# Row of norms by block transpose and two DMAs, row sums taken with the additions, squares on ScalarE, in a two-layer graph kernel

**Profile.** The page is one execution under the profiler, slowest core; times in us unless marked ns, Lnnn a source line. Parts: engine busy times, 40 slices in busy tenths (PEclk is TensorE's granted clock), DMA queues, the critical chain, the costliest instruction groups (busy, mean ns, idle before and its releaser), DMA issues.

```text
span 1200.0 us, 20652 instructions
## 1 busy us (share of the span) xinstructions
PE 1182.4 (99%) x6178; PEld 1006.4 (84%) x6178; DVE 1088.8 (91%) x2981; ACT 703.0 (59%) x1450; POOL 740.4 (62%) x1568
## 2 busy tenths in 40 slices
PE   9999999999999999999999999999999999999995
PEld 8888888888888888888888888888888888888873
DVE  5489999999999999999999999999999999999986
ACT  6556556656556566556556556566556565556553
POOL 2456566566566666666665666665666665656656
PEclk9999999999999999999999999999999999999997
DMA  7112223222222222232232223222222222222111
GB/s 232 60 55 95 81 88 97 89 87 90 80 90 96 88 90 92 76 97 98 80 97 88 73 96 97 84 93 88 78 90 98 88 89 88 82 87 97 56 60 61
DMA packets 58142, 106.51 MB, mean 89 GB/s; under 512 B 6576, under 2 KB 6704, under 8 KB 58032
## 3 DMA queue, kind: packets, MB, share of 16 engines
q1 hardware_dynamic: 58032, 105.21, 26.9%
HBM read 71.63 MB, written 33.55 MB: 88 GB/s over the span
## 4 chain that ended last, share of the span: by engine, by line
PE 94%; POOL 2%; DMA 2%; issue 1%; DVE 1%; ACT 0%; SPq 0%; POOLq 0%; DVEq 0%
PE v_ps L376 29%; PE hu_ps L362 19%; PE s_ps L416 15%; PE hu_ps L366 12%; PE kv_ps L405 7%; PE l_ps L431 7%; PE s_ps L396 2%; PE s_ps L442 1%; PE s_ps L447 1%; DMA xt<-xt_dram 1%; DMA work<-w_grav_dram 1%; POOL rstd L1010 0%; POOL x L1017 0%; PE s_ps L350 0%; POOL rstd L1002 0%
## 5 line engine op out<-in xcount | busy, mean ns | idle before, releaser
L376 PE MATMUL v_ps<-vo_w,ht 128*128 128x512 f32 x1512 | 378.2, 399 | 0.0
L376 PEld LDWEIGHTS v_ps<-vo_w,ht 128*128 128x128 f32 x1512 | 274.7, 188 | 53.6
L362 PE MATMUL hu_ps<-ht,u_hi 128*128 128x512 f32 x1016 | 274.4, 392 | 0.0
L362 PEld LDWEIGHTS hu_ps<-ht,u_hi 128*128 128x128 f32 x1016 | 182.9, 189 | 31.3
L416 PEld LDWEIGHTS s_ps<-hu,ht 128*128 128x128 f32 x1512 | 198.0, 191 | 9.8
L416 PE MATMUL s_ps<-hu,ht 128*128 128x256 f32 x1512 | 201.0, 283 | 0.0
L581 ACT ACTIVATE hu<-hu_ps 128x512 fp32r<-128x512 f32 x248 | 148.0, 597 | 79.1 <-PE hu_ps L366 79.1
L366 PE MATMUL hu_ps<-ht,u_lo 128*128 128x512 f32 x635 | 186.1, 390 | 0.0
L964 POOL TENSOR_SCALAR var_eps<-moments 128x2 f32<-128x2 f32 (+1 forms) x122 | 28.0, 230 | 252.3 <-DVE moments L772 252.3
L680 DVE TENSOR_TENSOR hu<-hu_ps,hu 128x512 fp32r<-128x512 f32 x254 | 170.6, 672 | 3.5 <-ACT hu L557 3.1
L930 POOL TENSOR_TENSOR ht<-xt,ht 128x512 fp32r<-128x512 f32 x128 | 169.7, 1338 | 3.6 <-DVE hu L680 3.6
(11 more groups left out here) (168 smaller groups left out, 2021.3 us busy)
## 6 DMA issues: line engine op xcount, KB each, us to landing
xt<-xt_dram SPq DMA_DIRECT2D x128, 256.0 KB, 3.0
xn<-x_dram SPq DMA_DIRECT2D x128, 256.0 KB, 2.8
out_dram<-rows SPq DMA_DIRECT2D x128, 256.0 KB, 2.0
xt<-w_lang_dram SPq DMA_DIRECT2D x4, 256.0 KB, 3.7
work<-w_grav_dram SPq DMA_DIRECT2D x1, 1024.0 KB, 8.0
xn<-w_v_dram SPq DMA_DIRECT2D x1, 1024.0 KB, 10.2
rows<-w_ot_dram SPq DMA_DIRECT2D x1, 1024.0 KB, 12.4
bias<-bias_dram SPq DMA_DIRECT2D x1, 256.0 KB, 9.7
```

Source lines behind the costliest of these rows:

```text
L362: pe.matmul(ps[:, :], u_hi[:, kind, d, c, :], ht[:, 0, (m // C) % 2, d, :, :], start=(d == 0), stop=False)
L376: mm = pe.matmul(v_bank(m)[:, :], ht[:, a, (m // GROUP) % 2, c, m % GROUP, :], vo_w[:, b, c, :], start=(c == 0 and (a, b) == VALUE_PASSES[0]),
```

**Old kernel.**

| | value |
|---|---|
| median of 3 runs | 1200.72 us (1200.62 to 1202.19) |
| profiled execution, its own time | 1201.82 us |
| span of its trace | 1200.0 us |
| TensorE matmul busy | 1182.4 us (99%) |
| VectorE busy | 1088.8 us (91%) |
| ScalarE busy | 703.0 us (59%) |
| GpSimd busy | 740.4 us (62%) |
| mean granted clock of TensorE | 0.993 of full |
| DMA, mean over the span | 89 GB/s |

**Task.**

```python
def layer0(h):                       # per graph: h is N x D
    z_l, z_g, v = h @ W_lang.T, h @ W_grav.T, h @ W_V.T
    zn  = z_l / max(norm(z_l, axis=-1), EPS)
    A_l = max(zn @ zn.T, 0) * (1 - eye)
    d2  = max(sq + sq.T - 2 * z_g @ z_g.T, 0)        # sq = sum(z_g ** 2, -1)
    A_g = exp(-d2 / (2 * sigma ** 2)) * (1 - eye)
    K_l, K_g = row_stochastic(A_l * adj), row_stochastic(A_g * adj)
    K = w_l * K_l + (1 - w_l) * K_g                  # w_l = sigmoid(gate_logit)
    return (K @ v) @ W_O.T
x = layernorm(x + layer0(x))
x = layernorm(x + (adj * adj).T @ x + bias)
```

**Modification.** The row of norms: VectorE transposes the broadcast column in 32x32 blocks, a DMA writes four rows of 32 values to memory, and a second DMA reads the 128 values back into all partitions. The weighted edges of K_l are taken one slot later, from that tile. The sums for both layer norms come with the additions (`accum_out`). Layer 1 is aggregated from the centred rows, with the reciprocal deviation put into its weights (`w1s`). The sums of squares come from ScalarE. The chunk's high part is now that of x/2, its low part is that of x, made on VectorE, and three weights are doubled to match. GpSimd has no 128x512 instruction left in the slots. The tail keeps its old way. Cut to its core:

```diff
+        norm_dram = nc.dram_tensor("norm_scratch", [2, C, 32], F32, kind="Internal").ap()
...
+        W_SCALE = [2.0, 2.0, 2.0, 1.0]
...
+        LN1, LN2 = range(END - 2), range(END - 3)
...
             for m in range(B + 4):
-                load_ahead(m)
+                if m < END:
+                    sp.wait_ge(block_turned, m + 1)
+                    sp.dma_start(norm_dram[m % 2], norm_turned[0:P:32, m % 2, :]).then_inc(norm_out, 16)
+                if m < END - C and m % C == C - 1:
+                    load_chunk(m + 2 * C)
+                if m < END:
+                    sp.wait_ge(norm_out, 16 * (m + 1))
+                    if m >= 2:
+                        sp.wait_ge(edges_l, m - 1)
+                    sp.dma_start(norm_cols[:, m % 2, :], norm_dram[m % 2].rearrange("c n -> (c n)").partition_broadcast(P)).then_inc(norm_in, 16)
                 if m >= 4:
                     sp.wait_ge(y_set, m - 3)
                     sp.dma_start(out_d[m - 4], y[:, m % 2, :]).then_inc(y_free[m % 2], 16)
+                load_ahead(m)
...
             def aggregate(g):
+                weight = w1
                 pe.wait_ge(x1_lo, g + 1)
+                if g < END - 2:
+                    weight = w1s
+                    pe.wait_ge(w1s_lo, g + 1)
                 if g >= 1:
                     pe.wait_ge(res2_set, g)
                 for a, b in PASSES:
-                    mm = pe.matmul(l1_ps[:, :], w1[:, a, :], x1[:, b, g % 2, :],
+                    mm = pe.matmul(l1_ps[:, :], weight[:, a, :], x1[:, b, g % 2, :],
                                    start=(a, b) == PASSES[0], stop=(a, b) == PASSES[-1])
                 mm.then_inc(l1_mm, 1)
...
-                turn_onto(s[:, P:2 * P], down_tile(g)[:, :])
+                down = turn_onto(s[:, P:2 * P], down_tile(g)[:, :])
+                if g < END:
+                    down.then_inc(turned, 1)
+                    return
                 pe.wait_ge(norm_set, g + 1)
                 pe.transpose(s[:, 2 * P:3 * P], inv_norm[:, g % 2:g % 2 + 1].broadcast_to([P, P]),
                              ident[:, :]).then_inc(turned, 1)
...
-                    act.activation(w_split(0, k, e), w_raw[k][:, e, :], ACT.Copy).then_inc(w_hi, 1)
+                    act.activation(w_split(0, k, e), w_raw[k][:, e, :], ACT.Copy, scale=W_SCALE[k]).then_inc(w_hi, 1)
...
-                act.activation(hi, raw, ACT.Copy).then_inc(ht_hi, 1)
-
-            def double_lo(m):
-                _, (_, lo) = raw_chunk(m)
-                act.wait_ge(ht_lo, m + 1)
-                act.activation(lo, lo.bitcast(F32), ACT.Copy, scale=2.0).then_inc(ht_two, 1)
+                act.activation(hi, raw, ACT.Copy, scale=0.5).then_inc(ht_hi, 1)
...
             def distance_exp(g):
                 if g >= END:
                     act.wait_ge(edges_g, g)
-                act.wait_ge(edges_l, g + 1)
+                    act.wait_ge(edges_l, g + 1)
+                else:
+                    act.wait_ge(turned, g + 1)
                 act.wait_ge(bias_set, g + 1)
                 act.activation(gauss[:, :], s_bank(g)[:, P:2 * P], ACT.Exp, scale=inv_s2,
                                bias=exp_bias[:, g % 2:g % 2 + 1]).then_inc(gauss_exp, 1)
 
             def x1_high(g):
-                act.wait_ge(x1_set, g + 1)
+                act.wait_ge(x1_set, g - END + 3)
                 act.activation(x1[:, 0, g % 2, :], x1f[:, :], ACT.Copy).then_inc(x1_hi, 1)
+
+            def centred_high(g):
+                act.wait_ge(mean1_set, g + 1)
+                act.activation(x1[:, 0, g % 2, :], res1[:, :], ACT.Identity,
+                               bias=neg_mean[:, g % 2, 0:1]).then_inc(x1_hi, 1)
+
+            def square_1(g):
+                if g >= 2:
+                    act.wait_ge(square2_set, g - 1)
+                act.activation(x1f[:, :], res1[:, :], ACT.Square, bias=neg_mean[:, g % 2, 0:1],
+                               accum_out=squares[:, g % 2, 0:1]).then_inc(square1_set, 1)
+
+            def square_2(g):
+                act.wait_ge(mean2_set, g + 1)
+                act.wait_ge(square1_set, g + 2)
+                act.activation(x1f[:, :], res2[:, g % 2, :], ACT.Square, bias=neg_mean[:, (g + 1) % 2, 1:2],
+                               accum_out=squares[:, (g + 1) % 2, 1:2]).then_inc(square2_set, 1)
+
+            def w1s_high(g):
+                act.wait_ge(rstd_set, g + 1)
+                act.activation(w1s[:, 0, :], w1f[:, 1, :], ACT.Copy, scale=rstd[:, g % 2, 0:1]).then_inc(w1s_hi, 1)
...
             for m in range(END):
                 p_copy(m)
+                if m - 2 in LN1:
+                    centred_high(m - 2)
                 v_high(m)
+                if m - 2 in LN1:
+                    square_1(m - 2)
                 hu_high(m, 0)
                 lower(m)
                 if m >= 4:
                     y_out(m - 4)
-                for q in twice(m):
-                    double_lo(q)
-                split_next(m, 0)
                 hu_high(m, 1)
                 if m >= 1:
                     kt_high(m - 1)
+                distance_exp(m)
+                if m - 3 in LN2:
+                    square_2(m - 3)
+                split_next(m, 0)
                 split_next(m, 1)
-                distance_exp(m)
+                if m - 2 in LN1:
+                    w1s_high(m - 2)
                 split_next(m, 2)
                 split_next(m, 3)
-                if m >= 2:
-                    x1_high(m - 2)
...
-                    rest(w_split(1, k, e), w_raw[k][:, e, :], w_split(0, k, e)).then_inc(w_lo, 1)
+                    dve.scalar_tensor_tensor(w_split(1, k, e), w_raw[k][:, e, :], W_SCALE[k],
+                                             w_split(0, k, e).bitcast(F32), ALU.mult, ALU.subtract).then_inc(w_lo, 1)
+
+            def split_ht(m):
+                raw, (hi, lo) = raw_chunk(m)
+                dve.wait_ge(ht_hi, m + 1)
+                dve.scalar_tensor_tensor(lo, hi.bitcast(F32), -2.0, raw, ALU.mult, ALU.add).then_inc(ht_lo, 1)
...
+                if g in LN2:
+                    dve.scalar_tensor_tensor(res2[:, g % 2, :], l1_ps[:, :], 1.0, bias[:, :], ALU.mult, ALU.add,
+                                             accum_out=sums[:, (g + 1) % 2, 1:2]).then_inc(res2_set, 1)
+                    return
...
+            def turn_norm(g):
+                dve.wait_ge(norm_set, g + 1)
+                if g >= 2:
+                    dve.wait_ge(norm_out, 16 * (g - 1))
+                dve.transpose(norm_turned[:, g % 2, :], inv_norm[:, g % 2:g % 2 + 1].broadcast_to([P, 32])).then_inc(block_turned, 1)
+
+            def invert(g):
+                dve.wait_ge(deg_floor, g + 1)
+                dve.reciprocal(recip[:, g % 2, :], floored[:, g % 2, :]).then_inc(deg_recip, 1)
+
+            def l_edges_by_row(g):
+                dve.wait_ge(norm_in, 16 * (g + 1))
+                dve.tensor_tensor(norm_cols[:, g % 2, :], norm_cols[:, g % 2, :], mask[:, :], ALU.mult).then_inc(over_norm, 1)
+                dve.wait_ge(over_norm, g + 1)
+                dve.wait_ge(gauss_exp, g + 1)
+                dve.scalar_tensor_tensor(edges[:, g % 2, 0, :], s_bank(g)[:, 0:P], 0.0, norm_cols[:, g % 2, :],
+                                         ALU.max, ALU.mult, accum_out=degree[:, g % 2, 0:1]).then_inc(edges_l, 1)
...
             def add_x(g):
                 dve.wait_ge(kv_mm, g + 1)
-                if g >= 1:
-                    dve.wait_ge(x1_set, g)
+                if g - 1 in LN1:
+                    dve.wait_ge(x1_lo, g)
+                    dve.wait_ge(square1_set, g)
+                elif g >= 1:
+                    dve.wait_ge(x1_set, g - END + 2)
                 dve.wait_ge(xn_in[g % GROUP], 16 * (g // GROUP + 1))
+                if g in LN1:
+                    dve.scalar_tensor_tensor(res1[:, :], kv_ps[:, :], 1.0, xn[:, g % GROUP, :], ALU.mult, ALU.add,
+                                             accum_out=sums[:, g % 2, 0:1]).then_inc(res1_set, 1)
+                    return
                 dve.tensor_tensor(res1[:, :], kv_ps[:, :], xn[:, g % GROUP, :], ALU.add).then_inc(res1_set, 1)
+
+            def centred_low(g):
+                dve.wait_ge(x1_hi, g + 1)
+                dve.scalar_tensor_tensor(x1[:, 1, g % 2, :], res1[:, :], neg_mean[:, g % 2, 0:1],
+                                         x1[:, 0, g % 2, :].bitcast(F32), ALU.add, ALU.subtract).then_inc(x1_lo, 1)
+
+            def w1s_low(g):
+                dve.wait_ge(w1s_hi, g + 1)
+                dve.scalar_tensor_tensor(w1s[:, 1, :], w1f[:, 1, :], rstd[:, g % 2, 0:1],
+                                         w1s[:, 0, :].bitcast(F32), ALU.mult, ALU.subtract).then_inc(w1s_lo, 1)
...
             for m in range(END):
+                if m >= 2:
+                    add_x(m - 2)
+                if m >= 1:
+                    l_edges_by_row(m - 1)
+                if m >= 3:
+                    w1s_low(m - 3)
                 diagonals(m)
```

(164 more changed lines are left out.)

4 lines of the change are left out of this document (1 added, 3 removed).

**Effect.** New time over old: 0.9904, so faster.

The changed kernel takes 1189.85 us (median of 4 runs, 1188.8 to 1190.14), the kernel before 1201.34 us in the same comparison (1200.62 to 1202.19). The ratio is 0.9904, with a 95% interval of 0.9891 to 0.9916: 11.5 us less. The forecast was 1187.5 us in a range of 1184.5 to 1193. The times compare undisturbed executions only: of the run with GpSimd's order changed, a fourth execution took 2202.09 us at a granted clock of 0.834 and is left out.

The account below looks back on a forecast made before the run. The prediction took TensorE, whose matmuls follow without a gap in the 124 steady slots, as the bound. It summed 1200.7 - 13.6 (transposes removed) + 0.5 (tail) = 1187.6 us and predicted 1187.5 us, range 1184.5 to 1193.

Parts of the forecast that it names:

- The main cause: In the 124 steady slots, one TensorE transpose of 0.11 us fewer per slot saves 13.6 us if nothing makes TensorE wait.
- its new slot: VectorE's work in one steady slot after the change, summed to about 7.3 us.
- 1.21 us of idle time: VectorE's idle time in its slot before the change, taken as room for the added work.
- 0.7 us for each square: Estimated time of each of the two squares that ScalarE gains in the slot.
- the lowered score copy: ScalarE's copy, behind about 0.8 us of extra work, ends near 604.4, still in time for its transpose before 605.00.
- The two DMAs: The norm row's write and read take 4 to 5 us, hidden by about 5.5 us before use in the next slot.
- the other outcome that the forecast named: DMAs queued behind 256 KB loads take over 7 us, TensorE waits 0.3 us per slot: 1224 us; chance of slower 0.06.
- The step that failed: the tail: The tail keeps its TensorE work and costs 0.5 us more.
- the reason that the forecast gave: The tail starts with the last row of edges still open, for which 0.5 us was added.
- 1200.7 us: Time of the kernel before, from which the forecast subtracted its gain.

**Why the prediction was right, and where it lost 2 us.**

**The main cause.** The kernel is bound by TensorE in its 124 steady slots, where matmuls follow without a gap, and the change takes one 0.11 us transpose out of each. The forecast was 124 x 0.11 = 13.6 us. The 124 slots became 14.2 us shorter (1108.15 to 1093.93 us), and the kernel 11.5 us faster (1201.34 to 1189.85 us). With the transpose alone put back into the changed kernel, read by nobody, the time was 1205.0 us and the slot at least 8.96 us again; with the transpose left out of the kernel before, and no row made at all, it was 1188.1 us. Together they show that the gain is that instruction. The put-back transpose cost 15.8 us in the slots and not 13.6; the difference is not explained. The fall of VectorE's busy time from 1088.8 to 906.7 us and of GpSimd's from 740.4 to 511.5 us bought no time by itself: the kernel with the transpose put back had both, and was 3.5 us slower than the kernel before.

**VectorE.** The forecast summed its new slot to about 7.3 us of work. It is 621.50 us busy between 200 and 1000 us, which is 6.9 us per slot of 8.85, so that step held, with more room than forecast. Its 1.21 us of idle time before the change was that of a quiet slot, though: VectorE was busy for 751.93 of the 800 us, which leaves 0.54 us per slot of 8.96. And the forecast did not say that the new room is a condition. With the row alone moved, and the statistics, the normalisation and the large GpSimd subtraction left as they were, the kernel took 1299.8 us, and 1260.0 us with VectorE's order repaired; there VectorE had 8.6 us of work per slot, waited for GpSimd in it, and TensorE waited for x1 and K. So in the orders that were tried, the rest of the change is what keeps the moved row free of charge. Which of its parts is needed (sums instead of statistics, the reciprocal on VectorE, or no large GpSimd instruction) was not separated.

**ScalarE.** The forecast took 0.7 us for each square and let the lowered score copy end 5.4 us into the slot. The square takes 0.72 us and its accumulator read 0.20 us more; the copy ends 606.28 - 601.01 = 5.3 us into the slot, 0.6 us before its transpose. Right, with little to spare.

**The two DMAs.** Forecast at 4 to 5 us, hidden by 5.5 us. They take 1.55 us from the first issue to the second and 2.9 us from there to landing, 4.4 us together; the row is read 5.3 us after the block transpose. Over the whole run VectorE waited 7.4 us for them in 13 slots, and TensorE did not wait for K in the 124 slots. The second DMA never took more than 4.3 us to land, so the other outcome that the forecast named, a pair of over 7 us, was far off; the danger that the runs showed is the loop through VectorE and GpSimd. The Trainium skill, "DMA: Bandwidth & Descriptors", section "Anatomy of one DMA — SWDGE (gpsimd) path", puts most of a transfer's fixed time, about 2 us, into the confirmation at the target. The 512-byte write with its 1.55 us is somewhat below that, on another path of issue, and no run here shows how the time divides.

**The step that failed: the tail.** The forecast said that the tail (the last four graphs) would cost 0.5 us more, because the last row of edges is still open when it begins. It cost 2.2 us (45.17 to 47.40). The reason is an order that the forecast did not look at. GpSimd makes the shift of graph 120 only after the floor and the coefficients of graph 123. ScalarE waits 1.76 us for it with the output of graph 120, and its next instruction is the score copy that everything in the tail hangs on. TensorE then waits 0.88 us for K. With the shift moved ahead of the two, and nothing else changed, the tail was 45.9 us and the kernel took 1188.65 us. TensorE then transposed the first K 4.29 us into the tail, against 4.25 in the kernel before, so the reason that the forecast gave held up next to nothing there. A fall of the granted clock to half for 3.4 us in the changed kernel's tail is not the reason either: with the transpose put back the clock was full in that stretch, and the tail took 47.2 us. The other 0.7 us was not traced to one place.

Of the 2.35 us between 1187.5 and 1189.85 us, the tail makes 1.7. The forecast also started from 1200.7 us, where the comparison gave 1201.34 (0.6), the start took 0.2 more, the slots gave 0.6 more than forecast, and 0.4 lies between the spans of the two traces and the medians.

**What to carry to other kernels.**

Where one engine's instructions follow without a gap, a change is worth the start-to-start distance of the instructions that it removes from that engine, times their number. Relief of the others only buys permission. Check that permission as a loop: sum the work of each in-order queue with its waits for other engines over one slot, since moving a small chain across the slot's edge, without the rest of the change, made the kernel 98 us slower here, and 59 us with a better order, while its own two VectorE instructions took half a microsecond per slot. At a boundary between loop and tail, look for a small instruction, late in one queue, that holds up a large one in another.

**What the runs showed of the hardware.**

**The clock in the tail.** The 12 value matmuls that follow the last waits for norms took 4.14 us in the changed kernel, 2.98 us in the kernel before. The windows of the changed kernel (span, busy time and count by engine, granted clock, DMA):

```profile
1140.80:1150.00 9.20, 8.10 (x58) 7.14 (x57) 6.56 (x29) 4.23 (x11) 5.66 (x16) 1.00 0.33 109
...
1158.90:1163.00 4.10, 4.10 (x14) 3.31 (x15) 3.05 (x15) 1.62 (x3) 3.73 (x9) 0.69 0.28 72
```

The granted clock, mean 0.69 over those 4.1 us, lay in part at the lower level (1.2 GHz instead of 2.4), after TensorE had been idle for 1.02, 0.88 and 0.30 us between short bursts. In the kernel before, the same matmuls (1171.34 to 1174.30 us) ran at 1.00, and with the shift moved ahead it was 1.00 again from 1158 to 1161 us. The fall neither comes from the wait for the shift nor makes the tail longer by what the matmuls lose. With the transpose put back, ScalarE waited 1.9 us for the shift and TensorE was idle for 1.02, 0.88 and 0.50 us, yet the clock was full in that stretch (12 value matmuls in 2.98 us), and the tail took 47.2 us, against 47.4 with the fall. With the transpose left out of the kernel before, where GpSimd's order is the old one, the clock fell all the same (12 value matmuls in 4.23 us), and the tail took 1186.4 - 1140.82 = 45.6 us, against 45.2. So about 1.1 us lost by the matmuls at the lower clock lengthened the tail by some 0.4 us at most, as far as these four tails can be compared. The Trainium skill, "TensorE: Matmul & The Clock Gate", section "What's actually happening", describes a gate that halves the array's clock by how busy it has been. The rows agree on the two levels; that nearly the same idle times came with a fall in one run and without one in another shows that these idle times alone do not tell when it comes.

**Transfers.** With the DMA pair in the queue the median from issue to landing rose from 3.0 to 3.7 us for the chunk loads, from 2.8 to 3.9 us for the row loads and from 2.0 to 3.2 us for the stores, while the mean rate rose only from 89 to 97 GB/s. Between 50 and 1180 us nothing waited for them. With the row alone moved and the loads issued ahead of the pair, the loads stayed at 3.0 and 2.8 us and the stores, issued behind it, took 3.1; with VectorE's order repaired as well the loads took 3.4 and 3.2, so the place in the queue is not all of it.

**Blocked instructions.** A 128x512 `tensor_scalar` on VectorE took 0.55 us alone and 1.50 us when it started 0.07 us after GpSimd's 128x512 subtraction of 1.3 us. In the changed kernel's slots no such pair is left.
